# Finishing batch 0's thresholds alone and reordering five engines' programs in an attention and mixture-of-experts kernel

### What is the reference?

```python
Q = (h @ Wq.T); K = (h @ Wk.T)                  # h: context, 512 x 128 per batch
sim = einsum over heads(Q, K) / (sqrt(d) * H)   # 512 x 512 per batch, summed over heads
threshold = top_k(sim, 153)[..., -1:]           # per row
A = sigmoid(sim) * (sim >= threshold)
A = (A + swapaxes(A)) * 0.5
gamma = sigmoid(gamma_raw)
x = x + (1 - gamma) * layernorm(x) + gamma * A
xt = layernorm(x)                               # 2048 tokens x 512
w, idx = top 2 of sqrt(softplus(xt @ gate.T)) (+ bias for the choice), w normalised
y = sum over the 2 chosen of w * (silu(xt @ W1[e].T) * (xt @ W3[e].T)) @ W2[e].T   # width 352
x = x + y + (silu(xt @ Ws1.T) * (xt @ Ws3.T)) @ Ws2.T                             # shared expert
```

### What was edited?

- Wq and Wk are multiplied once into one matrix, so that each batch has one projection (`left`) and its similarity uses the context itself as the other side.
- The search of batches 0 and 1 stays common, but the threshold stage runs for batch 0 first, then its adjacency, then the stage of batch 1 with batch 0's residual inside it. In the second search VectorE counts six tiles and ScalarE two.
- The sigmoid becomes 0.5 + 0.5 tanh(x/2), with gamma's factor folded in by a second activation over the whole batch; the turned half of the adjacency is added by transposes instead of matmuls with a scaled identity.
- The moments of batch 1's x are taken by VectorE instead of ScalarE; those of batches 2 and 3 move behind later work. The load of batch 1's x moves ahead of the shared expert's weights.
- The orders on TensorE, ScalarE, VectorE and GpSimd are rewritten accordingly, down to the last shared block: the first routed rows are turned before the last shared down product instead of after it, and its result is evicted after them.

The core of the diff (the orders are cut behind batch 2):

```diff
+    OWN = (NT, NT + 2)
...
+            def weights_turned():
+                pe.wait_ge(consts_ready, 1)
+                pe.wait_ge(wq_loaded, 16)
+                pe.wait_ge(wk_loaded, 16)
+                dst, done = take(("turned",))
+                nc.tensor.transpose(dst[:, 0:DC], wqkT_sb[:, 0, :], ident[:, :])
+                nc.tensor.transpose(dst[:, DC:2 * DC], wqkT_sb[:, 1, :], ident[:, :]).then_inc(done, 1)
+            def fold():
+                dst, done = take(("fold",))
+                nc.tensor.matmul(dst[:, 0:DC], wq_sb, wk_sb, start=True, stop=True).then_inc(done, 1)
+            def left(b):
                 pe.wait_ge(ctx_loaded[b], 16)
                 if b == 0:
-                    pe.wait_ge(wq_loaded, 16)
-                dst, done = take(("q", b))
-                nc.tensor.matmul(dst[:, :], wq_sb[:, :], ctx_sb[:, b % 2, :], start=True, stop=True).then_inc(done, 1)
-                if b == 0:
-                    pe.wait_ge(wk_loaded, 16)
-                dst, done = take(("k", b))
-                nc.tensor.matmul(dst[:, :], wk_sb[:, :], ctx_sb[:, b % 2, :], start=True, stop=True).then_inc(done, 1)
-                pe.wait_ge(qk_ready, 2 * (b + 1))
+                    pe.wait_ge(fold_ready, 1)
+                dst, done = take(("left", b))
+                nc.tensor.matmul(dst[:, :], wq_sb, ctx_sb[:, b % 2, :], start=True, stop=True).then_inc(done, 1)
+            def similarity(b):
+                pe.wait_ge(left_ready, b + 1)
                 for j in range(NT):
                     dst, done = take(("sim", b, j))
-                    nc.tensor.matmul(dst[:, :], q_sb[:, j * P:(j + 1) * P], k_sb[:, :],
+                    nc.tensor.matmul(dst[:, :], left_sb[:, b % 2, j * P:(j + 1) * P], ctx_sb[:, b % 2, :],
                                      start=True, stop=True).then_inc(done, 1)
-            def turn_adjacency(b, tiles=range(NT)):
-                if b == 0:
-                    pe.wait_ge(ident_g_ready, 1)
+            def turn_adjacency(b):
                 pe.wait_ge(adj_ready, NT * (b + 1))
-                for i in tiles:
+                for i in range(NT):
                     dst, done = take(("adjT", b, i))
-                    nc.tensor.matmul(dst[:, :], ident_g[:, :], adj[b % 2][:, i, :], start=True, stop=False)
+                    nc.tensor.matmul(dst[:, :], ident[:, :], adj[b % 2][:, i, :], start=True, stop=False)
                     for j in range(NT):
                         last = nc.tensor.matmul(dst[:, j * P:(j + 1) * P], adj[b % 2][:, j, i * P:(i + 1) * P],
-                                                ident_g[:, :], start=False, stop=j == NT - 1)
+                                                ident[:, :], start=False, stop=j == NT - 1, is_transpose=True)
                     last.then_inc(done, 1)
...
-            pe.wait_ge(consts_ready, 1)
-            for b in range(B):
-                attention(b)
+            weights_turned()
+            fold()
+            left(0)
+            left(1)
+            similarity(0)
+            similarity(1)
+            left(2)
+            left(3)
+            similarity(2)
+            similarity(3)
             turn_adjacency(0)
+            batch_rows(0)
+            pe.wait_ge(shared_split, 2)
+            gate_up(0, 0, 1, range(1))
             turn_adjacency(1)
-            batch_rows(0)
+            gate_up(0, 0, 1, range(1, MI))
             gate(0)
-            pe.wait_ge(shared_split, 2)
-            gate_up(0, 0, 1)
-            turn_logits(0)
             pe.wait_ge(shared_split, 3)
             down(0, 1)
             gate_up(1, 1, 1, range(1))
+            turn_logits(0)
             batch_rows(1, (0, 1))
             gate_up(1, 1, 1, range(1, MI))
             batch_rows(1, (2, 3))
             down(1, 1)
-            gate_up(2, 0, 1, range(1))
+            gate_up(2, 0, 1)
             gate(1)
-            gate_up(2, 0, 1, range(1, 2))
+            gate_up(3, 1, 1, range(1))
             turn_logits(1)
-            gate_up(2, 0, 1, range(2, MI))
+            gate_up(3, 1, 1, range(1, 2))
             down(2, 1)
             turn_adjacency(2)
             turn_adjacency(3)
-            batch_rows(2)
-            gate_up(3, 1, 1)
-            batch_rows(3)
+            gate_up(3, 1, 1, range(2, MI))
+            batch_rows(2, (0, 1))
+            down(3, 1)
+            batch_rows(2, (2, 3))
+            gate_up(4, 2, 1, range(1))
+            batch_rows(3, (0, 1))
             gate(2)
+            batch_rows(3, (2, 3))
+            turn_logits(2)
+            gate_up(4, 2, 1, range(1, 2))
...
-                nc.scalar.activation(adj[b % 2][:, :, :], sim[b][:, :, :], ACT.Sigmoid).then_inc(sig_ready, 1)
+                nc.scalar.activation(adj[b % 2][:, :, :], sim[b][:, :, :], ACT.Tanh, scale=0.5).then_inc(tanh_done, 1)
+                act.wait_ge(tanh_done, b + 1)
+                nc.scalar.activation(adj[b % 2][:, :, :], adj[b % 2][:, :, :], ACT.Identity, scale=gamma_c[:, 3:4],
+                                     bias=gamma_c[:, 3:4]).then_inc(sig_ready, 1)
...
-                for j in range(NT):
-                    last = nc.scalar.activation(signs[:, j % 2, :], sim[GROUP * g + 1][:, j, :], ACT.Sign, scale=-1.0,
-                                                bias=probe[:, 0, NT + j:NT + j + 1],
-                                                accum_out=probe[:, 1, NT + j:NT + j + 1])
-                    if j % 2:
+                for q in range(OWN[g], Q):
+                    last = nc.scalar.activation(signs[:, q % 2, :], sim[GROUP * g + q // NT][:, q % NT, :], ACT.Sign,
+                                                scale=-1.0, bias=probe[:, 0, q:q + 1], accum_out=probe[:, 1, q:q + 1])
+                    if q % 2:
...
-            attention(0)
-            attention(1)
+            left_kept(0)
+            left_kept(1)
+            similarity_kept(0)
+            similarity_kept(1)
             count(0, 0)
-            row_sums(0, 0, range(0, 2))
             count(0, 1)
-            row_sums(0, 0, range(2, NT))
-            count(0, 2)
-            row_sums(0, 1, range(0, 2))
-            count(0, 3)
-            row_sums(0, 1, range(2, NT))
-            sigmoids(0)
-            sigmoids(1)
             act.wait_ge(pads_ready, 1)
             weight_high(0, 1, 1, shared_hi_ready)
-            row_sums(1, 0)
-            row_sums(1, 1)
+            count(0, 2)
             weight_high(1, 1, 1, shared_hi_ready)
+            count(0, 3)
             weight_high(2, 1, 1, shared_hi_ready)
-            attention(2)
-            attention(3)
-            row_sums(2, 0)
-            row_sums(2, 1)
-            row_sums(3, 0)
-            row_sums(3, 1)
-            sigmoids(2)
+            sigmoids(0)
+            row_sums(0, 0)
+            row_sums(0, 1)
+            left_kept(2)
+            left_kept(3)
+            similarity_kept(2)
+            similarity_kept(3)
+            sigmoids(1)
             normed(0)
             batch_rows_high(0, range(NT))
-            normed(1)
-            sigmoids(3)
+            hidden_values(0, 0)
             count(1, 0)
-            logits_turned(0)
-            hidden_values(0, 0)
-            count(1, 1)
-            logits_kept(0)
             hidden_values(0, 1)
             hidden_high(0, 0)
             hidden_values(0, 2)
             hidden_high(0, 1)
+            normed(1)
             hidden_high(0, 2)
+            count(1, 1)
+            logits_turned(0)
+            hidden_values(1, 0)
+            batch_rows_high(1, (0, 1))
             count(1, 2)
             result(0)
-            hidden_values(1, 0)
-            count(1, 3)
-            batch_rows_high(1, (0, 1))
+            logits_kept(0)
             hidden_values(1, 1)
             hidden_high(1, 0)
             hidden_values(1, 2)
             hidden_high(1, 1)
+            count(1, 3)
+            hidden_high(1, 2)
             batch_rows_high(1, (2, 3))
-            hidden_high(1, 2)
+            sigmoids(2)
+            row_sums(2, 0)
+            row_sums(2, 1)
+            hidden_values(2, 0)
             result(1)
-            hidden_values(2, 0)
+            sigmoids(3)
...
-            def search(g, k):
-                for q in range(NT):
-                    last = nc.vector.tensor_scalar(above[:, q, :], tile_of(g, q), probe[:, 0, q:q + 1], None,
+            def search(g, k, fill=None):
+                for q in range(OWN[g]):
+                    unread = above[:, q, :] if q < NT else below[q % 2].bitcast(BF16)[:, 0:N]
+                    last = nc.vector.tensor_scalar(unread, tile_of(g, q), probe[:, 0, q:q + 1], None,
                                                    ALU.is_ge, ALU.add, accum_out=probe[:, 1, q:q + 1])
-                chained(last)
-                mine = probe[:, 1, 0:NT]
+                counted = mark(last)
+                if fill is not None:
+                    fill()
+                after(counted)
```

(157 more changed lines are left out.)

257 lines of the change are left out of this document (129 added, 128 removed).

### Where does the old version spend its time?

How to read it: one execution, slowest core, us unless ns; L and a number is a source line. 1 busy time by engine, 2 the same in 40 slices (tenths; PEclk the granted TensorE clock), 3 DMA queues, 4 the chain that set the end, 5 groups by cost and what they waited for, 6 DMA issues and landing times.

```text
span 485.7 us, 7934 instructions
## 1 busy us (share of the span) xinstructions
PE 413.8 (85%) x2792; PEld 360.8 (74%) x2792; DVE 288.3 (59%) x649; ACT 275.9 (57%) x515; POOL 193.8 (40%) x170
## 2 busy tenths in 40 slices
PE   6500399869889889999988999999999999999991
PEld 2100146669677687999888999999999999999991
DVE  1489678576985742993404556566565656566620
ACT  4499769886332464523326565656666656565631
POOL 2100219332331220424372455556665555555322
PEclk9965599889988899999999999999999999999996
DMA  7800023913202620332474788898888888898433
GB/s 238 299 1 0 1 86 120 363 44 45 43 3 44 241 107 1 45 45 32 131 190 109 191 252 248 260 254 211 239 208 229 241 239 251 250 258 243 70 45 43
DMA packets 28811, 71.88 MB, mean 148 GB/s; under 512 B 3344, under 2 KB 3600, under 8 KB 28784
## 3 DMA queue, kind: packets, MB, share of 16 engines
q1 hardware_dynamic: 19440, 50.58, 30.9%
q0 software_dynamic: 9344, 20.98, 23.1%
HBM read 50.57 MB, written 20.97 MB: 147 GB/s over the span
## 4 chain that ended last, share of the span: by engine, by line
PE 73%; ACT 14%; DVE 4%; POOL 3%; issue 3%; DMA 0%; POOLq 0%; ACTq 0%; DVEq 0%; SPq 0%
PE gu_bank L447 13%; PE gu_bank L448 13%; PE gu_bank L449 13%; PE y_bank L447 7%; PE y_bank L449 6%; PE y_bank L448 6%; ACT signs L715 4%; PE bank_t L436 4%; ACT signs L726 4%; PE bank_t L418 4%; PE bank_t L428 2%; PE bank_t L430 1%; PE bank_t L502 1%; ACT xn L657 1%; ACT adj L666 1%
## 5 line engine op out<-in xcount | busy, mean ns | idle before, releaser
L447 PE MATMUL gu_bank<-xT_hi,w_hi 128*128 128x256 f32 (+1 forms) x576 | 163.1, 283 | 1.7 <-DVE xT_lo L1286 1.7
L448 PE MATMUL gu_bank<-xT_lo,w_hi 128*128 128x256 f32 (+1 forms) x576 | 162.7, 282 | 0.0
L449 PE MATMUL gu_bank<-xT_hi,w_lo 128*128 128x256 f32 (+1 forms) x576 | 161.9, 281 | 0.0
L1300 DVE TENSOR_TENSOR w_lo<-w_raw,w_hi 128x1408 fp32r<-128x1408 f32 (+1 forms) x48 | 79.8, 1665 | 49.4 <-ACT w_hi L697 49.4
L447 PEld LDWEIGHTS gu_bank<-xT_hi,w_hi 128*128 128x128 f32 (+1 forms) x576 | 104.2, 181 | 2.9 <-DVE xT_lo L1286 1.9
L1514 POOL DMA_INDIRECT out<-y_sb,slot_token x32 | 68.5, 2142 | 91.6 <-ACT y_sb L920 86.7
L448 PEld LDWEIGHTS gu_bank<-xT_lo,w_hi 128*128 128x128 f32 (+1 forms) x576 | 103.9, 180 | 0.8
L449 PEld LDWEIGHTS gu_bank<-xT_hi,w_lo 128*128 128x128 f32 (+1 forms) x576 | 104.4, 181 | 0.0
L674 ACT ACTIVATE silu_g<-gu_bank 128x256 f32<-128x256 f32 (+1 forms) x72 | 27.6, 383 | 78.5 <-PE gu_bank L449 78.3
L697 ACT ACTIVATE w_hi<-w_raw 128x1408 fp32r<-128x1408 f32 (+1 forms) x51 | 71.7, 1407 | 0.1
L447 PE MATMUL y_bank<-w_hi,hidden_hi 128*128 128x512 f32 (+1 forms) x144 | 60.2, 418 | 7.7 <-POOL hidden_lo L1475 7.7
(11 more groups left out here) (174 smaller groups left out, 621.3 us busy)
## 6 DMA issues: line engine op xcount, KB each, us to landing
w_raw<-in_W1T SPq DMA_DIRECT2D x16, 704.0 KB, 5.4
w_raw<-in_W3T SPq DMA_DIRECT2D x16, 704.0 KB, 6.2
w_raw<-in_W2T SPq DMA_DIRECT2D x16, 512.0 KB, 4.8
x_sb<-in_x SPq DMA_DIRECT2D x4, 1024.0 KB, 7.6
out<-x_sb SPq DMA_DIRECT2D x4, 1024.0 KB, 5.6
xn_rows<-xn SPq DMA_DIRECT2D x4, 1024.0 KB, 5.6
out<-y_sb POOLq DMA_DIRECT2D x8, 512.0 KB, 5.8
w_raw<-in_W2T SPq DMA_DIRECT2D x16, 192.0 KB, 5.4
```

Of the source, the lines that this page charges most:

```text
L447: nc.tensor.matmul(dst, w[0], v[0], start=first, stop=False)
L448: nc.tensor.matmul(dst, w[0], v[1], start=False, stop=False)
L449: return nc.tensor.matmul(dst, w[1], v[0], start=False, stop=last)
L1300: nc.vector.tensor_tensor(lo[:, :, :], raw[:, :, :], hi[:, :, :].bitcast(F32), ALU.subtract).then_inc(w_split, 1)
```

### How long did it take before?

| what | us |
|---|---|
| median of 3 runs (lowest to highest) | 488.36 (486.54 to 488.42) |
| the profiled execution, own time | 487.77 |
| its span in the trace | 485.7 |
| TensorE matmul busy | 413.8 (85%) |
| VectorE busy | 288.3 (59%) |
| ScalarE busy | 275.9 (57%) |
| GpSimd busy | 193.8 (40%) |

### What happened to the run time?

The kernel now needs 4.9% less time.

| what | us |
|---|---|
| kernel before, beside these runs | 487.67 median (486.54 to 488.42, 4 runs) |
| changed kernel | 463.71 median (462.67 to 464.67, 4 runs) |
| ratio | 0.951, 95% interval 0.9476 to 0.9544 |
| profiled execution of the changed kernel, and its span | 462.97, 461.2 |

What follows compares the result with a forecast made beforehand. Routed experts keep TensorE full; before them, the shared expert's first rows and the adjacency of batches 2 and 3 set the time. Gains of 11 + 6 + 3.5 + 2 = 22 us gave 466 us, between 457 and 478.

Steps and rivals of the forecast that it cites:

- The step that named the threshold stage: Threshold stage of batches 0 and 1: ending it for batch 0 alone brings its adjacency at about 53 instead of 59.64 us.
- the earlier turn of batches 2 and 3: Batches 2 and 3, behind VectorE's residuals, search and thresholds: turning begins at about 138 instead of 149.29 us, 11 us gained.
- the later order: Last 27.40 us before the experts: the order there may close 2 of TensorE's 3.89 idle microseconds.
- The first down product: Shared expert, after batch 0's residual and norm: first down product at about 94 us instead of 106.03.
- The slower way that was feared: Second search waits for ScalarE's counts behind evictions; turning after 160 us, kernel about 492 us; chance of slower 0.05.
- Block 3's products: Before the turn of batches 2 and 3: two thirds of a gate-and-up product done earlier, an estimated 6 us.
- The transposes: Second parts of turned adjacency tiles, 0.89 us each, should halve as transposes: 3.5 us for eight tiles of batches 2 and 3.
- Folding the weights and tanh: Folding the weights and using tanh should hardly show in the time; no term in the sum.

### Why was the prediction right, and where its steps were off?

The forecast was 466 us (457 to 478), and 463.71 was measured. The mechanism held: the shared expert gets its rows earlier. That the sum came out so near is partly luck, because its terms erred in both directions.

**The main cause.** TensorE has the shared expert's first rows 12.8 us earlier (76.1 instead of 88.9 us) and then waits 8.2 us instead of 16.5 on the way to the routed experts. These begin at 235.1 instead of 259.4 us, and those 24.3 us are the whole gain: behind them both traces take 226 us. TensorE's way there in three stretches: up to the turn of the adjacency of batches 2 and 3, that turn, and from it to the experts (length, busy TensorE, weight loads, VectorE, ScalarE, GpSimd, granted clock, DMA), first the kernel before, then the changed one:

```profile
88.90:149.10 60.20, 52.73 (x345) 46.36 (x344) 45.92 (x125) 36.34 (x84) 18.77 (x24) 0.90 0.29 82
149.10:163.90 14.80, 14.80 (x83) 10.61 (x82) 9.22 (x17) 3.91 (x7) 2.83 (x5) 0.97 0.43 107
163.90:259.40 95.50, 86.50 (x666) 79.01 (x664) 47.56 (x158) 42.03 (x86) 34.98 (x43) 0.98 0.35 90
```

```profile
76.10:140.30 64.20, 59.25 (x417) 52.33 (x416) 56.13 (x169) 44.14 (x97) 21.22 (x31) 0.99 0.22 55
140.30:156.30 16.00, 12.81 (x51) 7.31 (x50) 10.62 (x22) 8.20 (x19) 8.53 (x15) 0.89 0.40 98
156.30:235.10 78.80, 78.62 (x618) 71.87 (x617) 48.92 (x159) 38.18 (x79) 31.53 (x38) 1.00 0.41 109
```

The first stretch is 4.0 us longer although it now holds batch 1's turn (5.4 us of work) and two parts of block 3's gate-and-up product (about 6 us): TensorE idles 5.0 instead of 7.5 us in it, and its granted clock is 0.99 instead of 0.90. The last one is 16.7 us shorter: block 3's two parts are gone from it, and of 9.0 us of idle time 0.2 are left.

In the kernel before, TensorE started on batch 0's gate at the lower of its two clock levels after the waits for rows: matmuls of 256 columns began 0.21 us apart until 91.9 us and 0.12 us after, and the gate took 4.4 us. In the changed kernel a product stands in front of the gate, which took 2.9; the product itself has the spacing of 0.21 us at its start, but for 1.8 us instead of 2.9. The Trainium skill, in "TensorE: Matmul & The Clock Gate", Part 1, says that the array runs at 1.2 or 2.4 GHz depending on how busy it has been; the two spacings here agree with two such levels.

**Where the first 12.8 us come from.** 9.0 of them lie ahead of batch 0's turn. In the kernel before, its adjacency was complete at 65.03 us and TensorE turned it from 68.92 on, when the similarities of batches 2 and 3 were made; in the changed kernel it was complete at 55.60 and turned from 59.96 on, again behind the similarities. These begin at 51.14 instead of 56.44 us, since ScalarE comes to the projections of batch 2 earlier (50.36 instead of 55.09; batch 1's row sums have gone to VectorE, and high parts of the weights were made during the search). And they take 8.8 instead of 12.5 us, with batch 3's projections no longer between them. No run undoes these two, so what each of them is worth is not shown. Another 2.7 us are ScalarE's row sums of batches 2 and 3: the first normalisation stood behind them until 83.54 us, although its scale and shift were ready at 80.84. The shorter turn gives 1.7 us, and 0.6 are lost again between the normalisation and the first product.

**What the runs give to each part.** With four parts undone together the kernel took 0.9822 of the time before, against 0.951 for the full change: 15.2 of 24.0 us are shown to come from them (11.6 to 18.8 by the ratio's interval, 0.9748 to 0.9896). ScalarE's row sums of batches 2 and 3 put back ahead of the first normalisation cost 5.9 us; one common threshold stage for batches 0 and 1 cost 3.6; both together 8.6. Matmuls instead of transposes cost 4.0, and the old order of the last two shared blocks 2.5. Each of these costs is known to about 2.5 us. The other 8.7 us lie in what was not undone: batch 1's turn behind the first product, batch 1's moments on VectorE, the gates, the second search's split, the order of the similarities and the folding of the weights. No run takes them apart.

**The step that named the threshold stage.** The prediction held that ending batch 0's thresholds first brings its rows forward. The adjacency did come at 52.86 us (forecast 53) and the normalisation at 70.17 (forecast about 70). But the normalisation of the kernel before did not wait for that stage: batch 0's adjacency lay ready for 3.9 us until the similarities were made, and then ScalarE's row sums stood in front. The stage decides only once the similarities come earlier: with one common stage in the changed kernel, TensorE waits 4.4 us for the adjacency. So the split is needed, but it was priced from VectorE's rows alone. Undoing it costs 3.6 us, undoing ScalarE's part 5.9.

**The sum.** The forecast added 11 us for the earlier turn of batches 2 and 3, 6 for block 3's products made ahead, 3.5 for the transposes in that turn and 2 for the later order. In the traces the 24.3 us are 8.8 for the earlier turn, about 6 for the products, 1.2 lost in the turn (16.0 instead of 14.8 us), 8.8 of idle time closed behind it, and about 2 of shorter work behind it, where the granted clock is 1.00 instead of 0.98. The term that was mis-sized is the later order: the forecast looked at the last 27 us ahead of the experts alone, where 3.9 us were idle, while the 68 us before them held another 5.1. The 6.8 us by which it was too small made up for the turn's start and the transposes, which gave less than forecast: in that the total was lucky.

**The first down product, forecast 94, began at 96.01 us.** What follows the normalisation was taken a little too short. Behind the first product TensorE turns batch 1, makes the rest of block 0 and the gate, and then waits 1.6 us for GpSimd's low part of the hidden values, and 0.6 more for the last of it.

**The turn of batches 2 and 3, forecast 138 us, came at 140.29.** The prediction had these batches wait for VectorE. But VectorE was ready: its adjacency began at 135.84 us, and TensorE got there only at 140.29, without a wait. The margin is small: with ScalarE's row sums put back in front, TensorE waited 1.7 us for the adjacency there. The slower way that was feared, a turn after 160 us because the second search waits for ScalarE's counts, did not come about.

**Block 3's products, forecast 6 us.** Put behind the turn again, they cost about 2.4 us, with an interval from no cost to 6: without them TensorE waits 3.2 us for logits and 1.9 for hidden values and does not reach the turn earlier, while the turn itself no longer waits 2.4 us. An engine's work done ahead is worth only the wait that it fills.

**The transposes, forecast 3.5 us from batches 2 and 3.** The second part of a turned tile does take 0.44 us instead of 0.89. The run without them cost 4.0 us, but most of it ahead of that turn: there the turns of batches 0 and 1 stand on the chain to the second search. The turn of batches 2 and 3 took 16.0 us with transposes, 16.1 with matmuls and 14.8 before. With transposes TensorE waits in it for VectorE's residuals (2.4 and 0.8 us), and in this execution the clock fell to 0.89. Where it stayed at 1.00, in the kernel with only the last two shared blocks in the order of before, the same turn with the same waits took 14.2 us; so 1.9 us of the 3.5 show in that turn.

**The tail, forecast 2 us for the last stretch,** measured 2.5: both waits of 1.7 and 1.4 us return with the old order of the last two blocks.

**Folding the weights and tanh, forecast to hardly show,** were not undone by any run. The similarities take 3.7 us less, but the folding and the new order changed together.

### What carries over to other kernels?

Before a change is priced on one engine, follow the chain from the instruction that releases the stage: here TensorE's similarities and a ScalarE queue in program order, with sums that nobody needed yet, stood in front of it, and the threshold stage had 3.9 us to spare. Where two engines meet at one instruction, the later one decides, and delays do not add there: the first normalisation came at 76.78 us with the common threshold stage, at 78.66 with the row sums in front and at 79.56 with both, against 70.17. Before a stage time of one trace is read as an effect, compare two traces of kernels that do the same up to there; here they differed by 1.7 us. And when a kernel for an experiment has another tile, put it behind all others, or the addresses are a second change.

### What was not expected of the hardware?

With the tiles behind one small tile moved by 64 bytes and the same sums in front, the kernel took 463.04 us, and with the addresses kept 468.41. Matmuls of 256 columns took 276 to 277 ns instead of 280 to 282, a gate-and-up product 8.35 instead of 8.70 us, an expert 13.22 instead of 13.54, at a granted clock of 1.00 in both. Three kernels with the addresses kept, run beside the one with the moved tiles, also had experts of 13.54 to 13.55 us. Which tile's address does it was not tried.

The turn of batches 2 and 3 ran at either clock level after the same wait. In the changed kernel TensorE waited 2.4 us inside the turn and the clock was 0.89 over it (16.0 us). In the kernel with only the last two shared blocks in the order of before and in the one with a common threshold stage it waited 2.3 and 2.4 us at the same place, and the clock was 1.00 (14.2 and 14.3 us). The first of these two, in the columns of the stretches above:

```profile
141.98:156.20 14.22, 11.07 (x51) 6.37 (x50) 10.62 (x21) 7.64 (x18) 8.66 (x15) 1.00 0.42 110
```

So the wait alone does not decide the level here, and what does is open.
